# The second projection: k projected first, its bf16 parts made on GpSimd, q's on VectorE

## The chip, the cores and the metric

One core of one Trainium2 chip runs the whole program in one launch. The metric is device time in microseconds (us), the median of several executions. Engines are named as in the profile: PE (TensorE, matmuls), PEld (its weight loads), DVE (VectorE), ACT (ScalarE), POOL (GpSimd) and SP (SyncE, which only issues DMAs here). A queue name with a q (SPq, ACTq) is the sequencer that issues DMAs.

## The reference, cut to what matters

The program is two layers of attention and feed-forward over 2 x 1024 tokens of 128 features. The change lies in the projection of the second layer's attention:

```
qkv = x @ Wqkv                                   # x: 2048 tokens x 128
q = qkv[..., :2 * Hx].reshape(Bx, 2 * NQ, Sx, HD)         # 256 columns
k = qkv[..., 2 * Hx:2 * Hx + G].reshape(Bx, NKV, Sx, HD)  # 64 columns
v = qkv[..., 2 * Hx + G:].reshape(Bx, NKV, Sx, HD)        # 64 columns
```

The kernel keeps the products of q and k near fp32 accuracy with bf16 matmuls: each fp32 value is written as a sum of three bf16 values, hi + mid + lo, called its parts.

## The kernel before, in words

The program is a chain of stages (`build`). Each stage is a `Stage` with its own buffers and semaphores; at its end all five engines meet in a barrier and the semaphores are cleared, so a stage starts when the slowest engine of the one before has finished, its awaited DMAs included. In order of time: norm0, proj0, attn0, comb0, route, moe (experts), norm1, masks, **proj1**, attn1, comb1, stash, tr (a six-layer transformer, the longest stage), final. The change touches proj1 (`stage_project1`, line 1124) alone. In the trace its tiles are called proj_... and parts.

What proj1 does before the change:

- SP loads the weights (line 1144). PE computes v in 16 token tiles (line 1164), then q's first 128 features, q's second 128 and k's 64 (line 1173), each for 4 chunks of 512 tokens, into 6 rotating PSUM buffers. The loop variable j is 0 and 1 for the two halves of q and 2 for k.
- ACT copies v out (line 1181) and then each chunk into `r0[:, j, :]` (line 1186), in the same order; each copy raises `mm_used`.
- DVE sets `vaug` and the tail of `parts` (lines 1198 and 1199), waits for the four copies of j, and makes the three parts with `split_parts` (lines 156 to 162): a cast to bf16, a subtraction, a cast, a subtraction, a cast, over 128 x 2048 elements (64 x 2048 for k). Each of the five waits for the one before through `Chain`. After each j it raises `split_done`.
- SP and ACT then each issue three DMAs per j, one per part, for the first and the second 128 tokens respectively: `move_q` (line 1112) for j 0 and 1, `move_k` (line 1120) for k. In front of that SP stores v (line 1146) and reads it back reordered with eight DMAs (line 1150) that it waits for. In the end SP and ACT wait for all nine of their DMAs to land, and the barrier follows.
- POOL has no work in this stage.

The next stage, attn1, starts with four memsets on POOL (lines 1435 to 1438), then SP loads what proj1 stored, POOL rearranges it (lines 1418 and 1423), and PE begins.

Of the kernel before, what the change touches and what calls it, by code (L numbers as in the profile page):

```python
# [11 lines left out]
P = 128  # L12
B, S, D = 2, 1024, 128
T = B * S
NT = T // P
CH = 512
NC = T // CH
# [4 lines left out]
HD = 8  # L22
# [133 lines left out]
def split_parts(link, dve, src, hi, mid, lo, r1, r2):  # L156

    link(dve.tensor_copy(hi, src))
    link(dve.tensor_tensor(r1, src, hi, ALU.subtract))
    link(dve.tensor_copy(mid, r1))  # L160
    link(dve.tensor_tensor(r2, r1, mid, ALU.subtract))
    link(dve.tensor_copy(lo, r2))
# [908 lines left out]
NQ1, NK1 = 32, 8  # L1071
# [36 lines left out]
def move_q(eng, d, parts, kv, ct, signal):  # L1108

    for part in range(3):  # L1110
        dst = d["q1"][part, :, bass.ds(kv, 1), ct * 16 * P:(ct + 1) * 16 * P]
        eng.dma_start(dst.rearrange("e o (c t) -> c e (o t)", t=P), parts[:, ct, part, bass.ds(kv * P, P)]
                      ).then_inc(signal, 16)


def move_k(eng, d, parts, kv, signal):

    for part in range(3):
        dst = d["k1"][part, :, bass.ds(kv, 1), :]
        eng.dma_start(dst.rearrange("e o (c t) -> c e (o t)", t=P), parts[0:NK1 * HD, 2, part, bass.ds(kv * P, P)]  # L1120
                      ).then_inc(signal, 16)


def stage_project1(nc, d, xnT, vaug, parts):

    with Stage(nc, "proj1") as st:
        w = st.sb("w", [P, 2 * D + 2 * NK1 * HD])  # L1130
        r0, r1, r2 = st.sb("r0", [P, 3, T]), st.sb("r1", [P, T]), st.sb("r2", [P, T])
        vtok = st.sb("vtok", [P, NT, NK1 * HD])
        ps = st.ps("ps", [P, 6, CH])
        pv = st.ps("pv", [P, 2, CH])
        loaded, mm_done, copied, chain = st.sem("loaded"), st.sem("mm_done"), st.sem("copied"), st.sem("chain")
        v_mm, split_done, stored, mm_used = st.sem("v_mm"), st.sem("split_done"), st.sem("stored"), st.sem("mm_used")
        v_ready, v_stored, v_loaded, ones_ready = (st.sem("v_ready"), st.sem("v_stored"), st.sem("v_loaded"),
                                                   st.sem("ones_ready"))
        block = st.block()
        NV = NK1 * HD  # L1140

        @block.sync
        def _(sp):
            sp.dma_start(w[:], d["wqkv1"]).then_inc(loaded, 16)
            sp.wait_ge(v_ready, 2)
            sp.dma_start(d["v1"].rearrange("(n p) c -> p n c", p=P), vtok[:]).then_inc(v_stored, 16)
            sp.wait_ge(v_stored, 16)
            sp.wait_ge(ones_ready, 1)
            for c in range(8):
                sp.dma_start(vaug[c:P:8, 0:B * NK1 * ST, 0:HD],  # L1150
                             d["v1"][:, c * HD:(c + 1) * HD].rearrange("(j t) e -> t j e", t=16)).then_inc(v_loaded, 16)
            sp.wait_ge(v_loaded, 16 * 8)
            for ct in range(2):
                sp.wait_ge(split_done, ct + 1)
                move_q(sp, d, parts, 0, ct, stored)
            sp.wait_ge(split_done, 3)
            move_k(sp, d, parts, 0, stored)
            sp.wait_ge(stored, 16 * MOVES)

        @block.tensor  # L1160
        def _(pe):
            pe.wait_ge(loaded, 16)
            for n in range(NT):
                mm = pe.matmul(pv[:, n // 8, (n % 8) * NV:(n % 8 + 1) * NV], xnT[:, n * P:(n + 1) * P],
                               w[:, 2 * D + NV:2 * D + 2 * NV], start=True, stop=True)
                if n % 8 == 7:
                    mm.then_inc(v_mm, 1)
            k = 0
            for j, (lo, hi) in enumerate(((0, D), (D, 2 * D), (2 * D, 2 * D + NV))):
                for c in range(NC):  # L1170
                    if k >= 6:
                        pe.wait_ge(mm_used, k - 5)
                    pe.matmul(ps[0:hi - lo, k % 6, :], w[:, lo:hi], xnT[:, c * CH:(c + 1) * CH],
                              start=True, stop=True).then_inc(mm_done, 1)
                    k += 1

        @block.scalar
        def _(act):
            for c in range(2):
                act.wait_ge(v_mm, c + 1)  # L1180
                act.copy(vtok[:, 8 * c:8 * c + 8, :].rearrange("p a b -> p (a b)"), pv[:, c, :]).then_inc(v_ready, 1)
            k = 0
            for j, rows in enumerate((P, P, NV)):
                for c in range(NC):
                    act.wait_ge(mm_done, k + 1)
                    act.copy(r0[0:rows, j, c * CH:(c + 1) * CH], ps[0:rows, k % 6, :]).then_inc(mm_used, 1)
                    k += 1
            for ct in range(2):
                act.wait_ge(split_done, ct + 1)
                move_q(act, d, parts, 1, ct, copied)  # L1190
            act.wait_ge(split_done, 3)
            move_k(act, d, parts, 1, copied)
            act.wait_ge(copied, 16 * MOVES)

        @block.vector
        def _(dve):
            link = Chain(dve, chain)
            dve.memset(vaug[:], 1.0).then_inc(ones_ready, 1)
            dve.memset(parts[:, :, :, T:], 0.0)
            for j, rows in enumerate((P, P, NV)):  # L1200
                dve.wait_ge(mm_used, NC * (j + 1))
                split_parts(link, dve, r0[0:rows, j, :], parts[0:rows, j, 0, 0:T], parts[0:rows, j, 1, 0:T],
                            parts[0:rows, j, 2, 0:T], r1[0:rows, :], r2[0:rows, :])
                dve.sem_inc(split_done, 1)


NLOADS = 3 + 4
# [1262 lines left out]
def build(nc, d):  # L2470
    with ExitStack() as ctx:
# [17 lines left out]
        with outer:  # L2489
            xT, sT = so("xT2", [P, T]), so("sT", [P, T])  # L2490
            stage_combine0(nc, d, xT, sT)
            stage_route(nc, d, xnT)
            stage_experts(nc, d, xnT, sT, xT)
            stage_norm(nc, "norm1", ident, xT, xnT)
            inner, si = scope()
            with inner:
                vaug1 = si("vaug1", [P, (B * NK1 + 1) * ST, HD + 1])
                identb, negmask = si("identb", [P, P], BF16), si("negmask", [P, 2, P], BF16)
                stage_masks(nc, d, ident, identb, negmask)
                parts1 = si("parts1", [P, 3, 3, T + AHEAD * P], BF16)  # L2500
                stage_project1(nc, d, xnT, vaug1, parts1)
                stage_attention1(nc, d, vaug1, parts1, ident, identb, negmask)
            stage_combine1(nc, d, sT)
            stage_stash(nc, d, xT, sT)
# [172 lines left out]
```

## Time and profile before

| | us |
|---|---|
| median of 3 runs | 3617.54 (3614.6 to 3618.68) |
| the profiled execution | 3624.41 |
| its span in the trace | 3622.7 |
| proj1, from the first DVE memset (974.06) to attn1's first memset on POOL (1020.32) | 46.26 |

Times in rows are microseconds from the span's start. In a row of the timeline come the start, the length, the engine, the line, the operation, output <- input with their shapes, the count of merged instructions, and in brackets how long the engine had been idle before and what ended that. Where several instructions are merged (x6), the length reaches from the first one's start to the last one's end.

### The profile page before, as it was taken

How to read it: one execution, taken by the hardware profiler on the slowest of the kernel's cores; microseconds unless marked ns; L12 is line 12 of the kernel's file. 1: busy time of each engine (PE TensorE's matmuls, PEld its weight loads, DVE VectorE, ACT ScalarE, POOL GpSimd, SP SyncE). 2: the span in 40 equal slices, each digit the busy share in tenths (PEclk: the TensorE clock that was granted, in tenths of full speed). 3: DMA queues.
4: the chain of work that ended last, by engine and by line, in shares of the span. 5: the costliest groups of instructions: out<-in, count | busy, mean ns of one | idle time of the engine just before them, and what ended most of it. 6: DMA issues, size and time to landing. Idle time of an engine off the chain costs nothing. (4 is left out here: it accounts for less than half of the span.)

```text
span 3622.7 us, 71446 instructions
## 1 busy us (share of the span) xinstructions
PE 2993.5 (83%) x22869; PEld 1618.3 (45%) x22869; DVE 2384.4 (66%) x4009; ACT 2093.3 (58%) x3817; POOL 1288.6 (36%) x1223
## 2 busy tenths in 40 slices
PE   2688888379638888848999999999999999999996
PEld 1333332133313222215655665565556556655654
DVE  6788888432458777746666666666666666666664
ACT  1477777212206666636666666666666666666664
POOL 0000000024126555525544453454345335544541
PEclk6588788689759999969999999999999999999998
DMA  5221221234221211141111111111111111111111
GB/s 190 97 83 45 70 81 55 66 88 110 42 32 35 35 35 35 34 138 43 52 35 43 42 51 31 49 40 47 43 42 51 31 49 40 51 32 49 43 32 43
DMA packets 195209, 200.28 MB, mean 55 GB/s; under 512 B 119077, under 2 KB 125877, under 8 KB 190090
## 3 DMA queue, kind: packets, MB, share of 16 engines
q1 hardware_dynamic: 193778, 195.46, 19.8%
q8 instruction: 207, 3.39, 0.4%
q14 instruction: 144, 1.18, 0.1%
q10 hardware_dynamic: 1080, 0.25, 0.0%
HBM read 99.84 MB, written 29.46 MB: 36 GB/s over the span
## 5 line engine op out<-in xcount | busy, mean ns | idle before, releaser
L2448 POOL TENSOR_TENSOR tr_t<-tr_t 128x512 f32<-128x512 f32 x384 | 490.3, 1277 | 681.0 <-DVE tr_t L2286 681.0
L2455 POOL TENSOR_TENSOR tr_nq<-tr_t,tr_rn 128x512 f32<-128x512 f32 x384 | 392.6, 1044 | 367.5 <-ACT tr_rn L2182 367.5
L1653 DVE TENSOR_REDUCE attn_mp<-attn_ps 128x1 f32<-128x512 f32 (+3 forms) x660 | 394.5, 657 | 145.1 <-PE attn_ps L1509 63.6
L2285 DVE TENSOR_TENSOR tr_t<-tr_ps,tr_tab 128x512 f32<-128x512 f32 x384 | 263.6, 686 | 241.1 <-ACT tr_sq L2156 241.0
L1984 PE MATMUL tr_ps<-tr_w,tr_xs 128*128 128x512 f32 x768 | 371.2, 605 | 26.8 <-DVE tr_xs L2319 22.6
L684 DVE TENSOR_REDUCE attn_mcol<-attn_ps 128x1 f32<-128x512 f32 x548 | 358.2, 683 | 44.9 <-PE attn_ps L529 35.1
L1615 ACT ACTIVATE attn_pr<-attn_ps 128x768 f32<-128x768 f32 (+2 forms) x352 | 295.2, 870 | 151.6 <-PE attn_ps L1536 150.8
L2170 ACT ACTIVATE tr_rd<-tr_ps 128x384 f32<-128x384 f32 x264 | 129.3, 490 | 374.8 <-PE tr_ps L2003 374.6
L1970 PEld LDWEIGHTS tr_ps<-tr_qT,tr_kT 64*128 64x128 f32 x4224 | 257.3, 188 | 176.5 <-issue 174.8
L1970 PE MATMUL tr_ps<-tr_qT,tr_kT 64*128 64x96 f32 (+1 forms) x4224 | 299.9, 281 | 31.3 <-ACT tr_kT L2191 20.1
L668 ACT ACTIVATE attn_pr<-attn_ps 128x512 f32<-128x512 f32 x512 | 273.1, 600 | 89.7 <-DVE attn_ps L706 68.9
L1464 POOL TENSOR_SCALAR_AFFINE_SELECT attn_pr<-attn_pr 128x256 f32<-128x256 f32 x256 | 221.8, 874 | 218.7 <-ACT attn_pr L1615 215.5
L2293 DVE TENSOR_TENSOR tr_pr<-tr_ps,tr_band 128x768 f32<-128x768 f32 x264 | 251.2, 952 | 58.0 <-PE tr_ps L1970 56.5
L2156 ACT ACTIVATE tr_sq<-tr_ps 128x512 f32<-128x512 f32 x384 | 227.2, 595 | 60.2 <-PE tr_ps L1984 58.1
L2286 DVE TENSOR_TENSOR tr_t<-tr_ps,tr_tab 128x512 f32<-128x512 f32 x384 | 261.5, 681 | 0.0
L2287 DVE TENSOR_REDUCE tr_ss<-tr_sq 128x8 f32<-128x512 f32 x384 | 259.7, 676 | 0.0
L2003 PE MATMUL tr_ps<-tr_pr,tr_ones 128*64 128x384 f32 x1056 | 230.7, 516 | 30.9 <-ACT tr_pr L2147 30.9
L2012 PEld LDWEIGHTS tr_ps<-tr_pr,tr_v 128*64 128x64 f32 x4224 | 204.7, 138 | 95.8 <-issue 88.9
L2033 PE MATMUL tr_ps<-tr_o,tr_w 128*128 128x192 f32 (+1 forms) x1152 | 206.0, 322 | 42.7 <-ACT tr_qT L2188 41.1
L529 PE MATMUL attn_ps<-attn_km,attn_qg 49*128 49x512 bf16 x548 | 160.7, 487 | 83.3 <-DMA attn_qg<-scratch_qp 50.1
L2033 PEld LDWEIGHTS tr_ps<-tr_o,tr_w 128*128 128x128 f32 x1152 | 184.8, 191 | 99.8 <-ACT tr_qT L2188 52.2
L2147 ACT ACTIVATE tr_pr<-tr_pr 128x768 f32<-128x768 f32 x264 | 224.1, 849 | 0.7 <-DVE tr_pr L2293 0.7
(262 smaller groups left out, 5120.7 us busy)
## 6 DMA issues: line engine op xcount, KB each, us to landing
tr_v<-tr_va SPq DMA_DIRECT2D x144, 192.0 KB, 2.6
attn_ka<-scratch_kp SPq DMA_DIRECT2D x72, 294.0 KB
tr_v<-tr_va SPq DMA_DIRECT2D x144, 128.0 KB, 2.3
moe_cb<-scratch_combineT SPq DMA_DIRECT2D x32, 512.0 KB
tr_w<-in_w_half SPq DMA_DIRECT2D x12, 1024.0 KB
tr_v<-tr_va SPq DMA_DIRECT2D x48, 256.0 KB, 2.4
scratch_kp<-proj_parts SPq DMA_DIRECT2D x36, 256.0 KB
attn_km<-scratch_kp SPq DMA_DIRECT2D x72, 98.0 KB
```

What stands on the lines that cost most here:

```text
L668: act.activation(pr[:, a % 8, :], ps[:, unit % RING, :], ACT.Exp, scale=SCALE).then_inc(exp_done, 1)
L684: dve.tensor_reduce(mcol[:, (m // (2 * ST)) % 2, c, m % (2 * ST):m % (2 * ST) + 1], ps[:, MAXB + pos % MAXRING, :], AX.X, ALU.max).then_in ...
L1615: act.activation(pr[:, (UNITS * s + a) % PRU, :, 0:width], ps[:, 2 * (a % 2):2 * (a % 2) + 2, 0:width], ACT.Exp, scale=SCALE).then_inc(exp ...
L1653: dve.tensor_reduce(dst, src, AX.X, ALU.max).then_inc(maxed, 1)
L1970: mm = pe.matmul(ps[:, SC0 + e, p * QT:p * QT + width], kT[rows, p, s * QT:s * QT + P], qT[rows, p, s * QT:s * QT + width], start=True, st ...
L1984: pe.matmul(ps[:, PQ + i, :], xs[:, b, WIN + t * P:WIN + (t + 1) * P], w[:, h, i * HC:(i + 1) * HC], start=True, stop=True).then_inc(proje ...
L2033: mm = pe.matmul(ps[:, X1, 0:width], w[:, h, 3 * HC + p * P:3 * HC + (p + 1) * P], o[:, p, slot:slot + width], start=(p == 0), stop=(p == ...
L2285: dve.tensor_tensor(out[0], product, table[0], ALU.mult)
L2286: dve.tensor_tensor(out[1], product[:, :, ::-1, :], table[1], ALU.mult).then_inc(rope_done, 1)
L2287: dve.tensor_reduce(ss[:, slot, i * HH:(i + 1) * HH], sq[:, i, :].rearrange("p (h e) -> p h e", e=DH), AX.X, ALU.add).then_inc(ss_ready, 1)
L2448: pool.tensor_tensor(t12[:, slot, i, 0, :], t12[:, slot, i, 0, :], t12[:, slot, i, 1, :], ALU.add).then_inc(summed, 1)
L2455: pool.tensor_tensor(nq[:, slot, i, :].rearrange("p (h e) -> p h e", e=DH), t12[:, slot, i, 0, :].rearrange("p (h e) -> p h e", e=DH), rn[ ...
```

## The change

PE and ACT take k first (j = 2), then the two halves of q. A GpSimd block is added that waits for k's four copies and for DVE's memsets, and makes k's three parts with the same five instructions, on buffers `p1` and `p2` of its own and a chain semaphore `pool_chain`. DVE makes the parts of the two halves of q alone. SP and ACT still move q's halves first and then k, now behind `pool_chain` at 5.

```diff
+        p1, p2 = st.sb("p1", [NK1 * HD, T]), st.sb("p2", [NK1 * HD, T])
+        pool_chain = st.sem("pool_chain")
...
-            sp.wait_ge(split_done, 3)
+            sp.wait_ge(pool_chain, 5)
             move_k(sp, d, parts, 0, stored)
...
-            for j, (lo, hi) in enumerate(((0, D), (D, 2 * D), (2 * D, 2 * D + NV))):
+            for lo, hi in ((2 * D, 2 * D + NV), (0, D), (D, 2 * D)):
...
-            for j, rows in enumerate((P, P, NV)):
+            for j, rows in ((2, NV), (0, P), (1, P)):
...
-            act.wait_ge(split_done, 3)
+            act.wait_ge(pool_chain, 5)
             move_k(act, d, parts, 1, copied)
...
-            dve.memset(parts[:, :, :, T:], 0.0)
-            for j, rows in enumerate((P, P, NV)):
-                dve.wait_ge(mm_used, NC * (j + 1))
-                split_parts(link, dve, r0[0:rows, j, :], parts[0:rows, j, 0, 0:T], parts[0:rows, j, 1, 0:T],
-                            parts[0:rows, j, 2, 0:T], r1[0:rows, :], r2[0:rows, :])
+            dve.memset(parts[:, :, :, T:], 0.0).then_inc(ones_ready, 1)
+            for j in range(2):
+                dve.wait_ge(mm_used, NC * (j + 2))
+                split_parts(link, dve, r0[:, j, :], parts[:, j, 0, 0:T], parts[:, j, 1, 0:T],
+                            parts[:, j, 2, 0:T], r1[:], r2[:])
                 dve.sem_inc(split_done, 1)
+
+        @block.gpsimd
+        def _(pool):
+            link = Chain(pool, pool_chain)
+            pool.wait_ge(mm_used, NC)
+            pool.wait_ge(ones_ready, 2)
+            split_parts(link, pool, r0[0:NV, 2, :], parts[0:NV, 2, 0, 0:T], parts[0:NV, 2, 1, 0:T],
+                        parts[0:NV, 2, 2, 0:T], p1[:], p2[:])
```

## Rows read from the trace of the kernel before

**Rows 1.** Page, part 1: busy time and share of each engine.
```profile
span 3622.7 us, 71446 instructions
PE 2993.5 (83%) x22869; PEld 1618.3 (45%) x22869; DVE 2384.4 (66%) x4009; ACT 2093.3 (58%) x3817; POOL 1288.6 (36%) x1223
```

**Rows 2.** Timeline of DVE in proj1 and at the start of attn1.
```profile
975.58 1.98 DVE L1199 MEMSET parts<- 128x2304 uint32 x1 [0.43 <-issue]
...
989.85 1.23 DVE L158 CAST parts<-proj_r 128x2048 bf16<-128x2048 f32 x1 [12.29 <-ACT proj_r L1186]
991.11 2.29 DVE L159 TENSOR_TENSOR proj_r<-proj_r,parts 128x2048 f32<-128x2048 f32 x1
...
997.02 1.23 DVE L162 CAST parts<-proj_r 128x2048 bf16<-128x2048 f32 x1
998.39 1.23 DVE L158 CAST parts<-proj_r 128x2048 bf16<-128x2048 f32 x1
...
1005.57 1.23 DVE L162 CAST parts<-proj_r 128x2048 bf16<-128x2048 f32 x1
1006.94 1.22 DVE L158 CAST parts<-proj_r 64x2048 bf16<-64x2048 f32 x1
...
1014.09 1.22 DVE L162 CAST parts<-proj_r 64x2048 bf16<-64x2048 f32 x1
```

**Rows 3.** Timeline of ACT and its DMA queue in proj1.
```profile
989.23 0.59 ACT L1186 COPY proj_r<-proj_ps 128x512 f32<-128x512 f32 x1 [0.27 <-PE proj_ps L1173]
...
992.66 0.59 ACT L1186 COPY proj_r<-proj_ps 128x512 f32<-128x512 f32 x1 [0.27 <-PE proj_ps L1173]
...
998.34 10.68 ACTq L1112 DMA_DIRECT2D scratch_q<-parts  x6
1015.39 2.88 ACTq L1120 DMA_DIRECT2D scratch_k<-parts  x3
```

**Rows 4.** Timeline of SP's queue in proj1.
```profile
987.63 9.48 SPq L1150 DMA_DIRECT2D vaug<-scratch_v  x8
1000.20 8.52 SPq L1112 DMA_DIRECT2D scratch_q<-parts  x6
1015.39 2.00 SPq L1120 DMA_DIRECT2D scratch_k<-parts  x3
```

**Rows 5.** Timeline of POOL around proj1.
```profile
939.27 1.26 POOL L1067 TENSOR_TENSOR moe_h<-moe_h,moe_cb 128x512 f32<-128x512 f32 x1 [1.30 <-DVE moe_h L1038]
1020.32 3.51 POOL L1435 MEMSET attn_qh<- 128x4096 bf16 x1 [79.80 <-POOLq L68]
```

**Rows 6.** Groups by line of POOL: busy us, mean ns | idle before.
```profile
L2448 POOL TENSOR_TENSOR tr_t<-tr_t 128x512 f32<-128x512 f32 x384 | 490.3, 1277 | 681.0 <-DVE tr_t L2286 681.0
L2455 POOL TENSOR_TENSOR tr_nq<-tr_t,tr_rn 128x512 f32<-128x512 f32 x384 | 392.6, 1044 | 367.5 <-ACT tr_rn L2182 367.5
L1423 POOL COPY attn_qt<-attn_qh 128x512 bf16<-128x512 bf16 x72 | 43.0, 614 | 0.0
L1418 POOL COPY attn_kh<-attn_kp 128x1024 bf16<-128x1024 bf16 x18 | 35.2, 1958 | 14.6 <-DMA attn_qh<-scratch_q 14.6
L487 POOL COPY attn_vh<-vaug 128x144 f32 x14 | 4.5, 324 | 497.0 <-PE attn_ps L592 497.0
L1433 POOL COPY attn_vh<-vaug 128x72 f32 x16 | 4.0, 253 | 0.0
L1436 POOL MEMSET attn_kp<- 128x2048 bf16 x1 | 1.8, 1805 | 0.0
```

**Rows 7.** Timeline in tr: DVE copies and products from SBUF, and POOL's instructions beside them.
```profile
1834.43 0.42 DVE L2317 COPY tr_xf<-xnT 64x512 f32<-64x512 f32 x1
...
1876.48 1.26 POOL L2448 TENSOR_TENSOR tr_t<-tr_t 128x512 f32<-128x512 f32 x1 [0.51 <-DVE tr_t L2286]
...
1877.16 0.87 DVE L2317 COPY tr_xf<-xnT 64x512 f32<-64x512 f32 x1
...
1850.96 0.69 DVE L2334 TENSOR_TENSOR tr_xn<-tr_xc,tr_rstd 128x512 f32<-128x512 f32 x1 [0.44 <-ACT tr_rstd L2202]
...
1893.65 1.28 POOL L2448 TENSOR_TENSOR tr_t<-tr_t 128x512 f32<-128x512 f32 x1 [0.51 <-DVE tr_t L2286]
...
1894.67 0.80 DVE L2334 TENSOR_TENSOR tr_xn<-tr_xc,tr_rstd 128x512 f32<-128x512 f32 x1 [0.25 <-ACT tr_rstd L2202]
```

**Rows 8.** Issues of k's moves in proj1: count, ns min/median/max, starts.
```profile
L1120 ACTq DMA_DIRECT2D scratch_k<-parts x3: 650/767/1400, 1015.4 to 1017.5; - x3
```

## The prediction

> **What bounds the kernel now.** The page comes first: no engine is busy all the time; PE has the largest share, 83% of the span [rows 1], and the stages meet in barriers. So the value of an edit in one stage is read inside that stage: a microsecond by which proj1 ends sooner or later goes to the end, since everything behind it waits at its barrier. The page's chain of work that ended last reaches back only some twenty microseconds into the last stage and says nothing about proj1; the timelines of its engines do.
>
> In DVE's timeline [rows 2] the reader sees three chains of five instructions, back to back. The first starts at 989.85, when ACT has copied the first half of q, and ends at 997.02 + 1.23 = 998.25 (8.40 us). The second runs from 998.39 to 1006.80 (8.41), the third, k's, from 1006.94 to 1014.09 + 1.22 = 1015.31 (8.37). Before 989.85 DVE waits for ACT. In the queues [rows 3, 4] each triple of DMAs goes out right behind its chain; the last, k's, starts at 1015.39 and ACT's ends at 1015.39 + 2.88 = 1018.27. POOL's first instruction of the next stage follows at 1020.32 [rows 5], 2.05 later (landing, barrier, clearing of semaphores). SP's eight reordering reads end their issue at 997.11 and hold q's first moves on SP until 1000.20 [rows 4], which is hidden: DVE is busy with the next chains until 1015. So DVE's three chains, ACT's three k issues and 2.05 us of closing set the end of the stage; POOL has been idle for 79.80 us.
>
> **The change part by part.**
>
> k first. PE and ACT do the same copies in another order. k's four take the place of q's first four, so k is ready at 989.23 + 0.59 = 989.82 and the first half of q at 992.66 + 0.59 = 993.25 [rows 3]. DVE's first chain can start 993.28 - 989.85 = 3.4 us later than now. DVE's memsets end at 977.56 [rows 2], so POOL's added wait on them costs nothing; nothing else is queued behind it on POOL, only the barrier.
>
> DVE loses one chain, 8.4 us plus a gap of 0.14.
>
> POOL gains five instructions over 2048 columns: three casts and two subtractions. No row shows POOL casting fp32 to bf16 or working on 2048 columns, so both are bounded by nearest rows [rows 6]. Fixed cost: copies of 72 and 144 columns take 253 and 324 ns, 0.99 ns a column, which leaves 253 - 71 = 182 ns. A subtraction: L2448 adds two full 128x512 tiles in 1277 ns, so (1277 - 182) x 4 + 182 = 4.56 us; from L2455, whose second operand is broadcast, 3.63; by plain times four, 5.11. I take 4.56, the operation nearest in form. A cast: 0.99 x 2048 + 182 = 2.20 us; from L1423's bf16 copies (614 - 182) x 4 + 182 = 1.91; at least the 1.81 of a memset of 2048 columns (L1436); at most (1958 - 182) x 2 + 182 = 3.73, from L1418, which reads in strides. I take 2.0, since the cast is contiguous as none of these copies is. POOL's work is 3 x 2.0 + 2 x 4.56 = 15.1 us, with bounds 12.7 and 21.4. By itself it would run from 989.9 to 1005.0, behind DVE's cover: q's second chain would not end before 1010.2.
>
> But the two engines do not run freely beside each other, and this decides the sign. In [rows 7] a DVE copy from SBUF to SBUF takes 0.42 us alone and 0.87 when it starts at 1877.16 under a POOL addition that ends at 1876.48 + 1.26 = 1877.74: it ends 0.29 behind POOL, so it did its work after POOL's end and only its start-up of some 0.14 us was hidden. Eleven of the 24 copies into tr_xf look like this. A DVE product of two SBUF tiles takes 0.69 alone and 0.80 when it starts 0.26 us ahead of POOL's end; it ends 0.54 behind that end, again its own time less 0.15. So a DVE instruction of these two kinds waits for the POOL instruction in flight, to its end. Every instruction of q's chains is of one of them: the casts go from SBUF to SBUF at 1.23 us for 2048 columns, about twice the speed of the subtractions (2.29), and the subtractions read two SBUF tiles. No row shows a POOL instruction that comes while a DVE one runs; I take it to wait too, because what POOL holds to its last column behaves like something one engine has at a time.
>
> The Trainium skill has this as a rule (SBUF — State Buffer, section "Who interferes with whom"): DVE and GpSimd share a pair of SBUF ports under an exclusive lock, taken by a DVE cast or copy in a two-port mode and, against a GpSimd instruction that reads SBUF, by a DVE instruction with two SBUF inputs; whichever issues second blocks until the first has ended. The trace agrees for DVE behind POOL (0.87 against 0.42); no row shows POOL behind DVE. With the rule in both directions the sum below stands, with DVE's wait alone it is the third rival's.
>
> The sum, then. From 989.9 on one of the two always has its turn, so the order hardly matters: POOL's 15.1 and DVE's two chains (8.40 + 0.14 + 8.41 = 16.95) follow one another, less the start-ups of the four DVE instructions that wait (4 x 0.14 = 0.56), plus 0.3 for POOL's hand-overs (an estimate; 0 to 1). In turns: POOL's cast and subtraction until 996.5, while DVE waits from 993.28; then DVE, POOL, DVE and so on; POOL's fifth ends near 1009.5, q's first chain near 1012.9, and its second at 989.9 + 15.1 + 16.95 - 0.56 + 0.3 = 1021.7 instead of k's at 1015.31: 6.4 us later.
>
> The moves. ACT's triple for q's second half now ends in 998.34 + 10.68 - 1006.80 = 2.22 us from its chain's end [rows 2, 3]. Now that is hidden under k's chain; after the change k's triple stands behind it on SP and on ACT, both ends of which the barrier awaits. POOL's wait in front of k's triple has long been met. k's three took 650, 767 and 1400 ns on ACT [rows 8]: between 3 x 0.65 = 1.95 and 2.88; I take 2.5, as the 1400 was an issue that started at once with SP's. The end of issue is 1021.7 + 2.22 + 2.5 = 1026.4 against 1018.27: 8.1 us later. The closing 2.05 us remain.
>
> So the stage takes 8 us longer: 3624.41 + 8 = 3632.4 for the profiled execution (span 3630.7), and, as that one lay 6.9 above the median, **3617.54 + 8 = 3625.5** for the median.
>
> **The rivals.**
>
> 1. POOL and DVE don't disturb each other (the other side: not slower). Then q's second chain ends at 993.28 + 16.95 = 1010.2, POOL's work is done at 1005.0, and issue ends at 1010.2 + 2.22 + 2.5 = 1014.9 against 1018.27: 3.3 us faster, 3614.2. It decides from the point at which POOL's chain stays under 22 us. For it speaks only that the change's waits allow it; against it [rows 7]. It is what would hold if the waiting in tr came from something else than the kind of instruction.
>
> 2. POOL is slower than taken: casts at 3.73 and subtractions at 5.11 give 21.4, that is 6.3 us more: 3631.8. For it: POOL's rows of one operation differ nearly twofold by operand form [rows 6], and mixed fp32 and bf16 operands are in none. Against: strides are what sets the slow row apart.
>
> 3. DVE waits for POOL, but POOL never for DVE. POOL runs through to 1005.0; DVE gets its first cast in at 996.5 and is held again until 998.5, 1003.1 and 1005.1; its fourth instruction ends at 1007.2, the first chain at 1008.5, the second at 1017.0. Issue ends at 1021.7: 3.5 us slower, 3621.0. Rows show nothing against it, but a resource that lets one in and not the other is the odder case.
>
> **How the numbers follow.** Chances: forecast 0.64, first rival 0.07, second 0.17, third 0.12. Something about 0.2% of the time, 7.2 us, is what a measurement of this kernel can tell from no change, so the borders are 3610.3 and 3624.8. The forecast's own range is 3622 to 3630: POOL's lower bound takes 2.4 off, half-way to its upper adds 3.2, the issues give 0.5 either way, and the three runs spread by 4.1. It lies across the upper border: about 0.37 of its 0.64 above it. Slower is then 0.37 + 0.17 and a little of the third rival, 0.55; faster needs a gain of 7.2, more than even the first rival gives, 0.03; the rest, 0.42, is within. The range reaches from 3618.5, which leaves out the first rival and some of the third, to 3632, which takes in most of the second.
>
> **What would show it.** In the changed kernel DVE's first cast of q should begin near 993.3 and last over 4 us instead of 1.23 (it waits for POOL's first subtraction), further casts and subtractions of q's first chain should be drawn out likewise, and q's second chain should take 8.4 undisturbed. POOL's subtractions, where nothing holds them, should take 4.6, its casts 2.0. attn1's first memset should come near 1028.5 instead of 1020.32. If q's first chain takes 8.4, the first rival holds. If POOL's five run back to back, the third does. If POOL's sum of undisturbed times is over 18, the second. The forecast is wrong as a whole if attn1 starts before 1020.

## The result

The changed kernel ran at a median of 3625.26 us (13 runs) against 3617.58 for the kernel before (13 runs beside it): a ratio of 1.0023, 95% interval 1.0013 to 1.0034. It is slower, by 0.1 to 0.3% in this timing. Timed a second time (e9 below) the ratio was 1.0012, interval 1.0000 to 1.0024. Single runs of the changed kernel lie between 3610.47 and 3638.99, so only medians can be compared. The profiled execution has a span of 3624.8 us, with time 3626.58.

Inside its stage the change can be measured far better than in the whole time. The stage is taken from here on from the start of DVE's memset of `parts` to attn1's first memset on POOL: 1020.32 - 975.58 = 44.74 us in the kernel before [rows 2, 5], and 1022.97 - 973.03 = 49.94 in the changed kernel, 5.2 us more.

DVE's timeline in the changed kernel (start, length, engine, line, operation, output <- input, idle time before) answers [rows 2]:

```profile
973.03 1.98 DVE L1201 MEMSET parts<- 128x2304 uint32 x1 [0.43 <-issue]
989.95 3.50 DVE L158 CAST parts<-proj_r 128x2048 bf16<-128x2048 f32 x1 [14.94 <-ACT proj_r L1188]
993.49 3.86 DVE L159 TENSOR_TENSOR proj_r<-proj_r,parts 128x2048 f32<-128x2048 f32 x1
997.38 4.96 DVE L160 CAST parts<-proj_r 128x2048 bf16<-128x2048 f32 x1
1002.38 3.86 DVE L161 TENSOR_TENSOR proj_r<-proj_r,parts 128x2048 f32<-128x2048 f32 x1
1006.27 1.23 DVE L162 CAST parts<-proj_r 128x2048 bf16<-128x2048 f32 x1
1007.64 1.23 DVE L158 CAST parts<-proj_r 128x2048 bf16<-128x2048 f32 x1
...
1014.82 1.23 DVE L162 CAST parts<-proj_r 128x2048 bf16<-128x2048 f32 x1
```

And POOL's, which answers [rows 5]:

```profile
986.35 1.88 POOL L158 CAST parts<-proj_r 64x2048 bf16<-64x2048 f32 x1 [48.05 <-ACT proj_r L1188]
988.31 4.06 POOL L159 TENSOR_TENSOR proj_p<-proj_r,parts 64x2048 f32<-64x2048 f32 x1
992.43 2.77 POOL L160 CAST parts<-proj_p 64x2048 bf16<-64x2048 f32 x1
995.28 5.98 POOL L161 TENSOR_TENSOR proj_p<-proj_p,parts 64x2048 f32<-64x2048 f32 x1
1001.32 2.77 POOL L162 CAST parts<-proj_p 64x2048 bf16<-64x2048 f32 x1
1022.97 3.51 POOL L1445 MEMSET attn_qh<- 128x4096 bf16 x1 [18.89 <-POOLq L68]
```

Read the two together. DVE's first cast is issued at 989.95, while POOL's subtraction runs until 992.37; the cast ends at 993.45, 1.08 behind that, and shows 3.50 instead of 1.23. POOL's second cast, issued at 992.43, finds DVE at work: it ends at 995.20, 1.75 behind DVE's end, and shows 2.77 instead of 1.88. DVE's subtraction is issued at 993.49 and ends at 997.35, 2.15 behind POOL. So it goes on in turns until POOL's fifth instruction has ended at 1004.09 and DVE's fourth at 1006.24; after that DVE runs undisturbed, 8.41 us for q's second half. q's first chain took 17.55 us where it took 8.40 before. A held-up instruction is simply longer in the timeline; no idle time in front of it tells of the wait.

The queues of ACT and SP at the end of the stage answer [rows 3, 4]:

```profile
1007.58 10.68 ACTq L1112 DMA_DIRECT2D scratch_q<-parts  x6
1018.30 2.59 ACTq L1120 DMA_DIRECT2D scratch_k<-parts  x3
...
1018.02 2.00 SPq L1120 DMA_DIRECT2D scratch_k<-parts  x3
```

k's moves go out right behind those of q's second half, though k's parts have been ready for 14 us; ACT's issue ends at 1020.89, 4.84 behind DVE's end at 1016.05. Before, it ended 2.96 behind it.

### The profile page after: what moved, and what is told of

It reads as the page before. It is cut to its first block and busy times, and to the rows that moved or that the text cites. A ratio compares the mean times of both kernels' runs of the same rounds, so it can differ in the third digit from the quotient of the medians.

```text
span 3624.8 us, 71447 instructions
## 1 busy us (share of the span) xinstructions
PE 2997.6 (83%) x22869; PEld 1622.5 (45%) x22869; DVE 2383.4 (66%) x4004; ACT 2091.0 (58%) x3817; POOL 1304.0 (36%) x1228
```

## The experiments

My theory is that POOL and DVE take turns, in both directions, and that the moves of q's second half have lost their cover. The rivals here are three: the longer chain has another cause in the new order; only DVE waits; POOL's share is a gain that something else eats up. All times of the stage are from the profiled execution of each kernel. The edits are cut to the lines that matter.

**Without POOL's work (e1).**

```diff
-            split_parts(link, pool, r0[0:NV, 2, :], ...)
+            pool.memset(parts[0:NV, 2, :, 0:T], 0.0).then_inc(pool_chain, 1)
```

> Left out: k's parts are not made; POOL zeroes them early in the stage and does nothing while DVE works. The stage is measured from the start of DVE's memset of parts to attn1's first memset on POOL: 44.74 us in the kernel before, 49.94 in the changed one. Turns (POOL and DVE hold each other up in both directions): without POOL's instructions DVE's first chain of q takes 8.40 again instead of 17.6, the second ends 9.1 us sooner, and the stage takes 40.8 (40 to 42). If DVE's drawn-out chain comes from something else in the new order (ACT's copies into r0, SP's reads into vaug, q later in the stage), the first chain stays near 17 and the stage near 50.

DVE's timeline (the first chain's first and last cast, and the start of the second chain):

```profile
976.38 1.98 DVE L1201 MEMSET parts<- 128x2304 uint32 x1 [0.43 <-issue]
994.10 1.23 DVE L158 CAST parts<-proj_r 128x2048 bf16<-128x2048 f32 x1 [15.74 <-ACT proj_r L1188]
...
1001.27 1.23 DVE L162 CAST parts<-proj_r 128x2048 bf16<-128x2048 f32 x1
1002.65 1.23 DVE L158 CAST parts<-proj_r 128x2048 bf16<-128x2048 f32 x1
```

The first chain takes 1002.50 - 994.10 = 8.40 us. attn1's first memset is at 1017.99, the stage 41.61. Order, ACT's copies and SP's reads are those of the changed kernel, so POOL's five instructions make the difference between 8.40 and 17.55. The stage is 0.8 longer than expected because q's first half was ready 17.7 us into the stage instead of 16.9 (this difference comes up again below, with the clock).

**POOL writes but doesn't read (e2).** Five memsets on POOL in the place of the five instructions.

```diff
+            for n in range(5):
+                link(pool.memset(p1[:, 0:(1 + n % 2) * T], 1.0))
```

> Left out: k's parts are not made; POOL zeroes them early and, when k's copies are there, runs five memsets (by the rows of memsets some 1.8, 3.5, 1.8, 3.5 and 1.8 us), which write SBUF and read nothing. If any POOL instruction holds DVE off, DVE's first subtraction takes more than 3 us as in the changed kernel and the first chain 14 us or more. If reading is what the two contend for in a subtraction, and both reading and writing in a cast, the subtractions take 2.29 and only the casts are drawn out: the first cast to some 2.8, the first chain 10 to 13 us. If only POOL's reads matter, the chain takes 8.4.

DVE's first chain in the timeline:

```profile
997.85 2.88 DVE L158 CAST parts<-proj_r 128x2048 bf16<-128x2048 f32 x1 [15.81 <-ACT proj_r L1188]
1000.77 2.29 DVE L159 TENSOR_TENSOR proj_r<-proj_r,parts 128x2048 f32<-128x2048 f32 x1
1003.10 4.02 DVE L160 CAST parts<-proj_r 128x2048 bf16<-128x2048 f32 x1
1007.15 2.29 DVE L161 TENSOR_TENSOR proj_r<-proj_r,parts 128x2048 f32<-128x2048 f32 x1
1009.48 1.23 DVE L162 CAST parts<-proj_r 128x2048 bf16<-128x2048 f32 x1
```

POOL's memsets, by their line (minimum, median and maximum ns, first and last start) and in the timeline, the second and third merged and the fourth and fifth merged:

```profile
L1215 POOL MEMSET proj_p<- x5: 1798/2763/3505, 994.3 to 1006.1; 64x2048 f32 x3, 64x4096 f32 x2
996.15 6.33 POOL L1215 MEMSET proj_p<- 64x4096 f32 x2
1002.53 6.32 POOL L1215 MEMSET proj_p<- 64x4096 f32 x2
```

The casts are drawn out (2.88 and 4.02 against 1.23), the subtractions are not (2.29), though each of them is issued while a memset runs on: the first at 1000.77, with POOL's third memset ending at 1002.48, the second at 1007.15, with the fifth ending at 1008.85. So the two kinds of DVE instruction meet POOL in different things: a subtraction, with its two inputs from SBUF, only where POOL reads; a cast also where POOL only writes. That is the Trainium skill's rule (SBUF — State Buffer, section "Who interferes with whom") in both of its halves, and the trace agrees: a cast in a two-port mode takes the whole shared pair, an instruction with two SBUF inputs contends only with a GpSimd instruction that reads. The runs show who waits for whom; that ports are the reason is the Trainium skill's account. For these chains it comes to this: POOL work that only writes is harmless beside the subtractions, and beside the casts not even that is.

**POOL behind DVE (e3).** One line: POOL waits for both of q's chains.

```diff
             pool.wait_ge(mm_used, NC)
+            pool.wait_ge(split_done, 2)
```

> POOL starts k's parts only when both of DVE's chains are done. Turns: both run undisturbed; DVE's chains take 8.40 each, POOL's casts 1.88 and its subtractions 4.06, 14.1 us with gaps, and the stage 16.9 + 16.95 + 14.1 + 2.8 + 2.1 = 52.8. That is only 2.9 more than in the changed kernel, although nothing overlaps any more except the 3.6 us that POOL has ahead of q. If overlapping had brought a real gain in the changed kernel, the stage would be longer by the overlap, 49.94 + 12 or more.

```profile
1012.10 1.88 POOL L158 CAST parts<-proj_r 64x2048 bf16<-64x2048 f32 x1 [69.03 <-DVEq L65]
1014.07 4.05 POOL L159 TENSOR_TENSOR proj_p<-proj_r,parts 64x2048 f32<-64x2048 f32 x1
1018.18 1.89 POOL L160 CAST parts<-proj_p 64x2048 bf16<-64x2048 f32 x1
1020.14 4.05 POOL L161 TENSOR_TENSOR proj_p<-proj_p,parts 64x2048 f32<-64x2048 f32 x1
1024.26 1.88 POOL L162 CAST parts<-proj_p 64x2048 bf16<-64x2048 f32 x1
1031.12 3.51 POOL L1446 MEMSET attn_qh<- 128x4096 bf16 x1 [4.98 <-POOLq L68]
```

The stage takes 1031.12 - 978.02 = 53.10 us (DVE's memset of `parts` started at 978.02); expected were 52.8. Here are the undisturbed prices: a cast 1.88, a subtraction 4.05, the five with their gaps 14.04. And giving up all overlap costs only 3.2 us. The last part is made 48.12 us into the stage instead of 43.02, 5.1 later: 3.6 of it is the head start that POOL had before q was ready, 1.0 the start-ups that were hidden under waits, 0.5 gaps. 1.9 come back, because q's moves lie under POOL's chain here and only k's follow it (2.91 to the end of ACT's issue instead of 4.84). So beyond its head start POOL's work in the changed kernel lies beside DVE's by the clock and takes its place by the work done.

**k first, all on DVE (e4).** POOL has no work; DVE makes k's parts, then q's.

```diff
-            for j in range(2):
-                dve.wait_ge(mm_used, NC * (j + 2))
+            for n, (j, rows) in enumerate(((2, NV), (0, P), (1, P))):
+                dve.wait_ge(mm_used, NC * (n + 1))
...
```

> k first on PE and ACT as in the changed kernel, moves in its order (q, q, k), but DVE makes k's parts, then q's, and POOL does nothing. Undoes the move to POOL alone. Turns: three chains of 8.4 from k's last copy, the stage 13.3 to 14.3 + 25.4 + 4.8 + 2.1 = 45.6 to 46.6: 0.9 to 1.9 above the kernel before (the moves of q's second half, no longer hidden) and 3.3 to 4.3 below the changed one. If POOL's share were a gain against DVE doing all, this would be longer than 49.94.

```profile
1002.56 10.68 ACTq L1112 DMA_DIRECT2D scratch_q<-parts  x6
1013.28 2.60 ACTq L1120 DMA_DIRECT2D scratch_k<-parts  x3
```

The stage took 1017.96 - 972.31 = 45.65 us: 0.9 above the kernel before and 4.3 below the changed one. DVE alone makes all three parts sooner than DVE and POOL together. Against the kernel before it loses 1.9 us by the moves of q's second half in front of k's and wins 1.0 because its first chain starts 13.25 us into the stage instead of 14.27 (the clock, see below).

**k's moves in the middle (e5).** The changed kernel with `move_k` behind the first `move_q` on SP and ACT.

> The changed kernel with k's moves put between those of q's two halves on SP and ACT. Turns with POOL's own end long before q's: k's moves go out right behind the first q's, under q's second chain, and the end of issue lies 2.2 behind DVE's end instead of 4.84: the stage takes 47.3 against 49.94, the time 2.6 us less than the changed kernel's 3625.3. If the end of the stage is set by something else than issue (a landing, POOL's end), it stays at 49.9.

ACT's queue:

```profile
1005.25 2.25 ACTq L1112 DMA_DIRECT2D scratch_q<-parts  x3
1007.53 2.60 ACTq L1120 DMA_DIRECT2D scratch_k<-parts  x3
1013.79 2.15 ACTq L1112 DMA_DIRECT2D scratch_q<-parts  x3
```

The stage took 1018.12 - 970.65 = 47.47 us, 2.5 less than the changed kernel's, with POOL's and DVE's instructions as long as there. The median came to 3622.96 (11 runs), ratio to the kernel before 1.0019, interval 1.0009 to 1.0028; the changed kernel's two timings, 1.0023 and 1.0012, lie on both sides, so the gain of 2.5 is read from the stage alone. The end of the stage is set by issue behind the last chain, and three of its six DMAs could have been covered.

**Casts on ACT (e6).** From the kernel before: ACT writes hi straight from PSUM and casts lo of q's halves; DVE keeps two subtractions and one cast, and starts on two pieces of q's first half.

```diff
                     act.copy(r0[0:rows, j, c * CH:(c + 1) * CH], ps[0:rows, k % 6, :]).then_inc(mm_used, 1)
+                    act.copy(parts[0:rows, j, 0, c * CH:(c + 1) * CH], ps[0:rows, k % 6, :]).then_inc(mm_used, 1)
...
+                act.wait_ge(r2_ready, ct + 1)
+                act.copy(parts[:, ct, 2, 0:T], r0[:, ct, :]).then_inc(split_done, 1)
...
+            for j, rows, lo, hi in ((0, P, 0, 2), (0, P, 2, 4), (1, P, 0, 4), (2, NV, 0, 4)):
+                dve.wait_ge(mm_used, 2 * (NC * j + hi))
```

> From the kernel before, without POOL: ACT writes hi straight from PSUM beside r0 and casts lo of q's two halves, so DVE has two subtractions and one cast for each, and starts on the first half of q in two pieces. If DVE's chains set the stage, DVE ends k at about 1008.4 instead of 1015.3 in the times of the kernel before, and the stage takes 38 us (37 to 41) against 44.74: time 3611 against 3617.6. If ACT becomes the bound (24 copies out of PSUM, two casts of 2048 columns and nine issues in a row), the stage takes 41 to 45 and the time doesn't move.

The timeline of DVE (q's second half) and of ACT (its cast of lo) beside it:

```profile
991.56 2.29 DVE L1207 TENSOR_TENSOR proj_r<-proj_r,parts 128x2048 f32<-128x2048 f32 x1
993.88 1.23 DVE L1208 CAST parts<-proj_r 128x2048 bf16<-128x2048 f32 x1
995.14 2.29 DVE L1209 TENSOR_TENSOR proj_r<-proj_r,parts 128x2048 f32<-128x2048 f32 x1
...
994.75 2.01 ACT L1192 CAST parts<-proj_r 128x2048 bf16<-128x2048 f32 x1
```

An ACT cast from SBUF to SBUF lies over a DVE cast and a DVE subtraction, and neither is longer than alone. The stage took 1009.73 - 972.64 = 37.09 us, 7.6 less than the kernel before; the median 3607.88 (9 runs), ratio 0.9978, interval 0.9968 to 0.9988. This version beats both kernels. It takes work off DVE in this stage as the change does, and gains. But it changes more than the engine (hi comes straight from PSUM, DVE starts on half a chain, k stays last), so the 7.6 is the worth of the whole edit and not of the casts on ACT alone.

**Both kernels once more (e7, e8), and three timed (e9 to e11).**

> The kernel before, once more, for the spread of the stage and of the others from one profiled execution to the next. The stage 44.7 give or take 1.2 (the point at which TensorE's clock rises within it), the other stages differ by several us with no change in them.

> The changed kernel, once more. The stage 49.9 give or take 1.2; DVE's first chain 17.4 to 17.8 again, POOL's instructions drawn out by the same amounts, as turns are a matter of the order alone.

The stage took 44.66 in the kernel before and 49.94 in the changed one, to within 0.1 of the first traces; DVE's drawn-out instructions came out within 12 ns of the first ones. The other stages are not so steady: attn0, which no kernel here changes, took between 553 and 565 us from barrier to barrier in the traces of all of them.

> The changed kernel, timed again. The stage is 5.2 us longer than in the kernel before, in two traces each, while the medians lie 7.7 apart, with an interval of 4.7 to 12.3. If a microsecond of the stage is a microsecond of the time and the rest is spread, this comes out nearer 5.2 (ratio 1.0014); if the change costs 2.5 us outside its stage as well, 7.7 again (1.0021 to 1.0023).

> k first, all parts on DVE, nothing on POOL. The stage was 45.65, 0.9 above the kernel before's 44.7. Stage alone: time within 2 us of the kernel before, ratio 1.0002. If projecting k first costs something outside the stage, ratio 1.0008 or more.

> POOL's chain behind DVE's two, nothing overlapping. The stage was 53.10, 8.4 above the kernel before. Stage alone: 3626, ratio 1.0023. If POOL's work costs something outside its stage, 2.5 us more: 1.0030.

Times of these sit beside the stage's difference to the kernel before (44.7) as follows; the medians of before lie between 3617.4 and 3618.5:

| kernel | stage, us longer | median, us longer | ratio and interval |
|---|---|---|---|
| changed, first timing | 5.2 | 7.7 | 1.0023 (1.0013 to 1.0034) |
| changed, second (e9) | 6.2 | 4.0 | 1.0012 (1.0000 to 1.0024) |
| k's moves in the middle (e5) | 2.8 | 5.6 | 1.0019 (1.0009 to 1.0028) |
| k first, all on DVE (e10) | 1.0 | 3.7 | 1.0008 (0.9995 to 1.0021) |
| POOL behind DVE (e11) | 9.5 | 9.8 | 1.0029 (1.0018 to 1.0040) |
| casts on ACT (e6) | -7.6 | -9.5 | 0.9978 (0.9968 to 0.9988) |

Five of the six intervals take in the stage's difference (0.1% is 3.6 us); e5's begins at 3.3, just above its 2.8. Each stage is that of one execution, and it can lie 1 us off with the clock (below). The two timings of the changed kernel, 7.7 and 4.0, lie on both sides of their stage's 5.2 and 6.2. That fits a cost within the stage alone. Yet of the five timings with k first three stand 2.5 to 2.8 above their stage, one 0.3 above and one 2.2 below, so a cost of a microsecond or two outside the stage is neither shown nor excluded; it stays open.

The stage of the changed kernel itself comes in two lengths, 49.94 and, in e9, 50.93. The table of windows, 13 us from the memset of `parts` on, shows why (stretch, length, then busy time and instructions of PE, PEld, DVE, ACT and POOL, then granted clock, DMA's share and GB/s); first the changed kernel, then e9, then the second stretch of the kernel before:

```profile
973.03:983.43 10.40, 9.82 (x36) 7.84 (x37) 1.98 (x1) 1.75 (x3) 0.00 (x0) 0.50 0.11 25
983.43:986.03 2.60, 2.60 (x7) 0.76 (x6) 0.00 (x0) 1.48 (x3) 0.00 (x0) 0.99 0.50 109
```

```profile
973.53:983.93 10.40, 9.88 (x36) 7.88 (x37) 1.98 (x1) 1.75 (x3) 0.00 (x0) 0.50 0.11 25
983.93:986.53 2.60, 2.60 (x4) 0.60 (x3) 0.00 (x0) 0.79 (x2) 0.00 (x0) 0.60 0.48 104
```

```profile
985.98:988.58 2.60, 2.60 (x4) 0.86 (x3) 0.00 (x0) 0.80 (x2) 0.00 (x0) 0.58 0.46 100
```

PE is busy nearly all the time in both, and at half the full clock (1.2 of 2.4 GHz) in the first stretch; in the second the grant is 0.99 in the one and 0.60 in the other, where it rises later, and POOL starts on k 986.35 - 973.03 = 13.3 us into the stage in the one and 14.3 in the other. The kernel before has the rise in the later place in both of its traces (0.58 above; its first chain starts at 14.27 [rows 2]), the changed kernel in the earlier one in two of three. With the rise in the same place the change costs 50.93 - 44.74 = 6.2 us. That is two things added: 1.9 for the moves of q's second half that lost their cover (4.84 against 2.96) and 4.3 for POOL's share against DVE doing all (49.94 against e4's 45.65, both with the early rise). The kernel of e3 shows the same two lengths, 53.10 and, in e11, 54.23. Of the ten traces with k first four have the later rise (e1, e2, e9, e11), so it doesn't follow from the order alone; what decides it is not shown.

## Why the prediction was right, step by step

- **The mechanism** was right: DVE and POOL hold each other up, in the order that was worked out, four DVE instructions drawn out and q's second chain at 8.41. With the measured prices the prediction's own sum closes: POOL's 13.8 and DVE's 16.95, less the start-ups that seven waits hide (0.6 on DVE, 0.4 on POOL), are 29.7, and from POOL's first cast to the end of q's second chain the trace has 1016.05 - 986.35 = 29.70. The direction that no row of before showed, POOL behind DVE, is shown by POOL's 2.77 and 5.98 against 1.88 and 4.05 (e3). That rules out the third rival; the first rival's arrangement is what e1 shows without POOL's work (41.61, that is 3.1 less than before, where it had 3.3).
- **What decided the sign** was the 0.87 against 0.42 in [rows 7]: without that row the sum would have been a gain of 3. It showed one direction only. That POOL waits too stood in no row; it was worth the 4.5 us between the third rival's 3.5 and the forecast's 8.
- **The signs** that were named came out in kind and not all in size. DVE's first cast was to last over 4 us and lasted 3.50, since POOL's cast and subtraction in front of it took 6.0 and not 6.6 and POOL's head start was 3.6 and not 3.4. attn1's first memset was to come near 1028.5; in the times of the kernel before it came at 975.58 + 49.94 = 1025.5. The profiled execution was to have a span of 3630.7 and had 3624.8.
- **The size** of the stage's cost was too large: 8.1 forecast, 6.2 measured with the same clock and 5.2 in two of three traces. Two terms of the sum were mis-sized. POOL's work: 15.1 taken, 3 x 1.88 + 2 x 4.06 = 13.8 measured. Subtraction and cast were each nearer the lower bound: 4.06 between 3.63 and 5.11, 1.88 between 1.81 and 3.73. The hand-overs: +0.3 taken; they save 0.4 instead, since a POOL instruction that waits hides its start-up as DVE's do (1.75 behind DVE's end against 1.88 alone, 3.91 against 4.06). Together 2.0 of 8.1. The rest, 1.0, is the place of the clock's rise, which the forecast took to be that of the one trace of before.
- **The moves** were right: 4.72 forecast from q's last part to ACT's last issue, 4.84 measured; the closing 2.05 came out at 2.08.
- **The time** of 3625.5 agrees with the first 3625.26 by luck: 8 us forecast and 7.7 found, of which the stage accounts for 5.2 to 6.2. With both timings the change costs 4 to 8 us. The border that the prediction drew for slower, 7.2 us, lies between the two: by it the first timing is slower and the second is not.
- **The second rival** (slow casts on POOL) fell: a contiguous cast runs at the price of a memset of the same columns, 1.88 against 1.81.

## What to carry to other kernels

Before work is moved from DVE to POOL, look at what runs on DVE meanwhile: in this case casts from SBUF to SBUF took turns with POOL, subtractions of two SBUF tiles did so where POOL read SBUF, and copies from SBUF to SBUF waited for POOL [rows 7]. Then the sum of both engines' times counts, and POOL's price is the higher one (for the same 64x2048, a cast 1.88 against 1.22 us, a subtraction 4.05 in e3 against 2.28 in e4). An old trace may hold the sign of it: one instruction of the same shape that takes two lengths, the longer one where POOL is busy. And when the last-made tile changes, let the order of the moves change with it, so that the tile that is ready early leaves early.

## What the runs showed of the hardware that was not expected

- A POOL instruction that waits for DVE hides 0.13 (cast) to 0.15 us (subtraction) of its own time under the wait, as DVE's do (0.14 to 0.15), so alternating costs nothing at the hand-over.
- POOL's memsets, which only write, delay DVE's casts (2.88 and 4.02 against 1.23) and leave its subtractions alone (2.29).
- The casts hold up those memsets in turn: two of e2's three memsets of 2048 columns took 2.76 us, the one ahead of q's chain 1.80.
- The first of ACT's three issues for k takes 1.23 us behind other issues and 1.40 when it starts after idle time and together with SP's first [rows 8]; the others take 0.65 to 0.77. Which of the two makes the 1.40 is not shown.
